# Lambda's chain on GpSimd during attention, V turned by VectorE's block transposes, first loads and selectors in another order

### What does this kernel compute?

```python
def layer(x):                       # x: (2, 1024, 128) f32
    xn = layernorm(x)
    return x + attention(xn) + zones(xn)

def attention(x):                   # 16 subheads of 8 features, 8 values heads of 16
    q = rope(x @ Wq.T) * 8 ** -0.5
    k = rope_inverse_scale(x @ Wk.T)
    v = (x @ Wv.T).reshape(b, t, 8, 16)
    probs = softmax(einsum('bhtd,bhsd->bhts', q, k))        # 16 maps of 1024 x 1024 a batch
    lam = exp(sum(lq1 * lk1)) - exp(sum(lq2 * lk2)) + LAMBDA_INIT
    diff = probs[:, :, 0] - lam * probs[:, :, 1]            # pairs of subheads
    a = einsum('bhts,bhsd->bhtd', diff, v)
    a = a * rsqrt(mean(a * a) + 1e-5) * (1 - LAMBDA_INIT)
    return a @ Wo.T

def zones(x):                       # 3 of 8 zones for each batch element, 128 -> 512 -> 128
    w, picks = normalised_top3(softmax(tanh(mean_t(x) @ W1 + b1) @ W2 + b2))
    return sum(w[e] * (gelu(x @ Wa[e]) @ Wb[e]) for e in picks)
```

### What does the change do?

Lambda's chain leaves VectorE: GpSimd does it in two parts, ahead of its work of steps 13 and 61 of attention, with VectorE's reciprocal at step 29. V is no longer turned by TensorE: ScalarE copies its projection, VectorE turns 32x32 blocks, sixteen DMAs put them in place, and GpSimd copies them beside ones. The SyncE queue loads X's batch 0, the weights, the constants and X's batch 1 in this order; the strips come last on ScalarE's queue, and the selectors' copy stands behind batch 0's chunks. The quads of batch 0's first group go through all tiles with K's first half before the second. The second pair of strips is made in units 1 and 2 of the loop, and GpSimd's low halves of projections 2 and 3 stand behind the first two units' own. The warm-up has 27 matmuls for 30, and 4 for 2 behind `turn(1)`. V's ones are written by GpSimd for 1024 columns of the buffer, not for 4096. The diff, without declarations:

```diff
 ROT_BUFS = 6
-WARM_UP = 30
+WARM_UP = 27
 STEPS = SEQ // BANK * TB
...
 RING, B_PV = (4, 5, 7), 6
+def quad(t):
+    return (t % FC, t // FC) if t < TB else (t // 2, t % 2)
...
 PROJ_BANK = ((4, 5), (6, 0), (1, 4), (5, 6), (4, 5), (4, 5))
-STRIP_BANK = (0, 0, 7, 1)
+STRIP_BANK = (0, 0, 1, 1)
 V_BANK = (2, 3, 2, 3)
-ADD_AT, LOW_AT = (3, 4), (6, 8)
+ADD_AT, LOW_AT = (6, 7), (9, 11)
+V_LOADS = GB * (P // QUAD)
+VALUES_AT = (5, 13)
...
+        vB = rot[:, 2:4, :, :].rearrange("p m r t -> p (m r t)")
         k_scr = nc.dram_tensor("k_scr", (GROUPS, P, SEQ), F32, kind="Internal").ap()
...
         def _(sp):
-            for b in range(BATCH):
+            def x_load(b):
                 sp.dma_start(X[:, b * TB:(b + 1) * TB, :],
+            x_load(0)
+            sp.dma_start(w_in[:], wqkv).then_inc(w_arr, 16)
+            sp.dma_start(cst[:], consts).then_inc(c_in, 16)
+            x_load(1)
             for kind in range(2):
...
             raw_next(2)
+            sp.wait_ge(vb_done, CHUNKS)
+            sp.sem_inc(sp_waited, 1)
+            for a in range(GB):
+                for q in range(P // QUAD):
+                    rows, feats = slice(QUAD * q, QUAD * (q + 1)), slice(QUAD * a, QUAD * (a + 1))
+                    sp.dma_start(V1[rows, 2 * SEQ:].rearrange("p (n j) -> p n j", j=P)[:, :, feats],
+                                 vB[feats, :].rearrange("p (n q j) -> p n q j", n=TILES, q=P // QUAD)[:, :, q, :]).then_inc(v_in, 16)
             max_rows(0)
...
             rope_low(0)
+            pool.wait_ge(pick_done, 2)
             rope_low(1)
             rope_add(3)
-            rope_low(2)
             wa_zone(0)
-            rope_low(3)
             wb_zone_low(0)
                 h_low(n)
-                if n == 1:
+                if n < 2:
+                    rope_low(2 + n)
+                if n == 3:
                     wa_zone(1)
...
                 pool.sem_inc(pool_waited, 1)
-                nc.gpsimd.tensor_copy(Vg[:, par].rearrange("p a h d -> p (a h d)"),
-                                      V1[:, bass.ts(i, TB * 2 * QUAD)]).then_inc(vg_done, 1)
-            pool.wait_ge(v_out, CHUNKS)
+                if i < 2:
+                    nc.gpsimd.memset(Vg[:, par].rearrange("p a h d -> p (a h d)"), 1.0).then_inc(ones_done, 1)
+                    pool.wait_ge(ones_done, i + 1)
+                nc.gpsimd.tensor_copy(Vg[:, par, :, :, 0:DV], V[:, i // GB, :, i % GB]).then_inc(vg_done, 1)
+            pool.wait_ge(v_in, 16 * V_LOADS)
             v_group(0, 0)
...
+            def lambda_first():
+                nl, ab = lt[:, 0:1], lt[:, 1:2]
+                pool.wait_ge(lam_exp, 1)
+                nc.gpsimd.tensor_scalar(nl, lam_e[:, 1:2], LAMBDA_INIT, lam_e[:, 0:1], ALU.subtract,
+                                        ALU.subtract).then_inc(lam_link, 1)
+                pool.wait_ge(lam_link, 1)
+                nc.gpsimd.tensor_scalar(ab, nl, -1.0, nl, ALU.mult, ALU.max).then_inc(lam_link, 1)
+                pool.wait_ge(lam_link, 2)
+                nc.gpsimd.tensor_scalar(ab, ab, 1.0, None, ALU.add).then_inc(lam_under, 1)
+            def lambda_second():
+                nl, cc, c2, nlc = (lt[:, k:k + 1] for k in (0, 2, 3, 4))
+                pool.wait_ge(lam_over, 1)
+                nc.gpsimd.tensor_scalar(cc, cc, LAMBDA_RANGE, 1.0, ALU.mult, ALU.min).then_inc(lam_link, 1)
+                pool.wait_ge(lam_link, 3)
+                nc.gpsimd.tensor_tensor(c2, cc, cc, ALU.mult).then_inc(lam_link, 1)
+                nc.gpsimd.tensor_tensor(nlc, nl, cc, ALU.mult).then_inc(lam_link, 1)
+                pool.wait_ge(lam_link, 5)
+                nc.gpsimd.tensor_scalar(epsc[:], c2, EPS, SQRT_LEAST, ALU.mult, ALU.max).then_inc(lam_link, 1)
+                nc.gpsimd.tensor_scalar(limit[:], c2, FLT_MAX, None, ALU.mult).then_inc(lam_link, 1)
+                nc.gpsimd.tensor_scalar(comb[:], cst[:, C_E0:C_E0 + 2 * QUAD], cc, None, ALU.mult).then_inc(lam_link, 1)
+                nc.gpsimd.tensor_scalar(comb_1[:], cst[:, C_E1:C_E1 + 2 * QUAD], nlc, None, ALU.mult).then_inc(lam_link, 1)
+                pool.wait_ge(lam_link, 9)
+                nc.gpsimd.tensor_tensor(comb[:], comb[:], comb_1[:], ALU.add).then_inc(comb_done, 1)
             for s in range(ALL_STEPS):
+                if s == LAMBDA_AT[0]:
+                    lambda_first()
+                if s == LAMBDA_AT[2]:
+                    lambda_second()
                 if s % 4 == 1 and 4 <= s // 4 < 4 + TILES:
...
         def _(act):
-            act.dma_start(cst[:], consts).then_inc(c_in, 16)
-            act.dma_start(w_in[:], wqkv).then_inc(w_arr, 16)
-            act.dma_start(h[0:QUAD, 0, :], strips).then_inc(sel_in, 16)
             for dst, src in ((w1_in, w1), (b1_in, b1), (w2_in, w2), (b2_in, b2), (lam_in, lam), (wo_in, wo)):
                 act.dma_start(dst[:], src).then_inc(s_in, 16)
+            act.dma_start(h[0:QUAD, 0, :], strips).then_inc(sel_in, 16)
             act.wait_ge(fills, 1)
...
             def values_turn(c):
                 act.wait_ge(vt_ps, c + 1)
-                if c >= 2:
-                    act.wait_ge(v_done, c - 1)
-                nc.scalar.activation(vT[:, c % 2, :], ps[:, V_BANK[c], :], ACT.Copy).then_inc(vt_done, 1)
-            def values_out(c):
-                act.wait_ge(v_done, c + 1)
-                for k in range(FC):
-                    last = nc.scalar.activation(
-                        V[:, c // CB * GB:(c // CB + 1) * GB, (c % CB) * FC + k, :, 0:DV],
-                        ps[:, V_BANK[c], k * P:(k + 1) * P].rearrange("p (g h d) -> p g h d", g=GB, h=2), ACT.Copy)
-                last.then_inc(v_out, 1)
+                nc.scalar.activation(zT[:, c * BANK:(c + 1) * BANK], ps[:, V_BANK[c], :], ACT.Copy).then_inc(vt_done, 1)
             act.wait_ge(c_in, 16)
-            act.wait_ge(sel_in, 16)
-            nc.scalar.activation(sel[:].rearrange("p k m -> p (k m)"), h[0:QUAD, 0, :], ACT.Copy).then_inc(sel_done, 1)
             root(0)
             xn_high(1)
+            act.wait_ge(sel_in, 16)
+            nc.scalar.activation(sel[:].rearrange("p k m -> p (k m)"), h[0:QUAD, 0, :], ACT.Copy).then_inc(sel_done, 1)
             root(1)
...
             nc.scalar.activation(lt[:, 6:7], eps[:], ACT.Gelu_apprx_tanh).then_inc(warm, 1)
-            act.wait_ge(fills2, 1)
-            act.wait_ge(fill_out, 64)
-            values_out(0)
+            values_turn(2)
             strip_evacuate(1)
-            values_out(1)
-            values_turn(2)
             values_turn(3)
             rope_high(3)
-            values_out(2)
...
                 act.wait_ge(hs_free, H_BUFS + sum_steps(c))
+                if c == 0:
+                    act.wait_ge(vb_done, CHUNKS)
                 nc.scalar.activation(zT[:, c * BANK:(c + 1) * BANK], ps[:, c, :], ACT.Copy).then_inc(z_out, 1)
             wb_zone(0)
-            strip_evacuate(2)
             for n in range(UNITS):
                 gelu(n)
-                if n == 0:
-                    values_out(3)
-                if n == 1:
-                    strip_evacuate(3)
+                if n in (3, 4):
+                    strip_evacuate(n - 1)
                 if n in LOW_AT:
...
             def reduce_slot(t, k):
-                tile, sh, j = t // 2, t % 2, PLACE[k]
+                (tile, sh), j = quad(t), PLACE[k]
                 dve.wait_ge(slot_made[j], t + 1)
...
             rotary(3)
-            reduce_slot(0, 0)
-            reduce_slot(0, 1)
             rotary(4)
-            reduce_slot(0, 2)
-            reduce_slot(0, 3)
+            for k in range(GJ):
+                reduce_slot(0, k)
             rotary(5)
-            def lambdas():
-                nl, ab, cc, c2, nlc = (lt[:, k:k + 1] for k in range(5))
-                dve.wait_ge(lam_exp, 1)
-                link(nc.vector.scalar_tensor_tensor(nl, lam_e[:, 1:2], LAMBDA_INIT, lam_e[:, 0:1],
-                                                    ALU.subtract, ALU.subtract))
-                link(nc.vector.tensor_scalar(ab, nl, -1.0, None, ALU.mult))
-                link(nc.vector.tensor_tensor(ab, ab, nl, ALU.max))
-                link(nc.vector.tensor_scalar(ab, ab, 1.0, None, ALU.add))
-                link(nc.vector.reciprocal(cc, ab))
-                link(nc.vector.tensor_scalar(cc, cc, LAMBDA_RANGE, 1.0, ALU.mult, ALU.min))
-                link(nc.vector.tensor_tensor(c2, cc, cc, ALU.mult))
-                link(nc.vector.tensor_scalar(epsc[:], c2, EPS, SQRT_LEAST, ALU.mult, ALU.max))
-                link(nc.vector.tensor_scalar(limit[:], c2, FLT_MAX, None, ALU.mult))
-                link(nc.vector.tensor_tensor(nlc, nl, cc, ALU.mult))
-                link(nc.vector.tensor_scalar(comb[:], cst[:, C_E0:C_E0 + 2 * QUAD], cc, None, ALU.mult))
-                nc.vector.scalar_tensor_tensor(comb[:], cst[:, C_E1:C_E1 + 2 * QUAD], nlc, comb[:],
-                                               ALU.mult, ALU.add).then_inc(comb_done, 1)
```

(78 more changed lines are left out.)

### What does the profiler show before the change?

How to read it: one execution, slowest core, us unless ns; L and a number is a source line. 1 busy time by engine, 2 the same in 40 slices (tenths; PEclk the granted TensorE clock), 3 DMA queues, 4 the chain that set the end, 5 groups by cost and what they waited for, 6 DMA issues and landing times.

```text
span 427.6 us, 7728 instructions
## 1 busy us (share of the span) xinstructions
PE 412.2 (96%) x2750; PEld 191.0 (45%) x2750; DVE 383.8 (90%) x737; ACT 344.1 (80%) x459; POOL 146.1 (34%) x179
## 2 busy tenths in 40 slices
PE   8998999999999999999999999999999999999996
PEld 6664566566665333333333333333333333335544
DVE  4989999999999899999999999999999999888575
ACT  2787765675654799889899989989999999989993
POOL 4159998988863500111020110120103303420000
PEclk9999999999999999999999999999999999999999
DMA  9726760400000060020002054000000000000003
GB/s 268 304 92 208 264 231 22 138 13 1 3 0 2 16 233 2 4 98 4 2 1 101 1 129 71 3 2 2 3 2 2 3 0 3 2 3 2 2 2 100
DMA packets 21872, 24.95 MB, mean 58 GB/s; under 512 B 11818, under 2 KB 16106, under 8 KB 21578
## 3 DMA queue, kind: packets, MB, share of 16 engines
q1 hardware_dynamic: 21096, 23.60, 17.5%
q10 hardware_dynamic: 738, 0.86, 0.8%
HBM read 14.49 MB, written 8.65 MB: 54 GB/s over the span
## 4 chain that ended last, share of the span: by engine, by line
PE 74%; DVE 11%; ACT 7%; issue 5%; DMA 1%; POOL 1%; ACTq 0%
PE ps L1395 21%; PE ps L1358 16%; PE ps L1248 13%; ACT E L809 6%; DVE part_max L924 6%; PE ps L1320 4%; PE ps L1173 3%; PE ps L1175 3%; PE ps L1174 3%; PE ps L1386 3%; PE ps L1321 2%; PE ps L1322 2%; PE ps L1376 2%; DMA X<-in_x 1%; PE ps L1350 1%
## 5 line engine op out<-in xcount | busy, mean ns | idle before, releaser
L924 DVE TENSOR_REDUCE part_max<-ps 128x1 f32<-128x512 f32 x512 | 320.6, 681 | 21.9 <-PE ps L1248 15.0
L809 ACT ACTIVATE E<-ps 128x1024 f32<-128x1024 f32 x256 | 245.3, 1029 | 29.3 <-PE ps L1358 25.9
L1395 PE MATMUL ps<-E,Vg 128*32 128x512 f32 x896 | 119.3, 604 | 0.0
L1248 PE MATMUL ps<-K,Q 32*128 32x512 f32 x384 | 104.2, 463 | 1.4 <-DVE part_max L924 1.1
L1358 PE MATMUL ps<-Q,K 32*128 32x512 f32 x320 | 70.8, 489 | 2.1 <-ACT E L809 1.4
L559 POOL TENSOR_TENSOR hL<-h,hH 128x512 fp32r<-128x512 f32 x48 | 61.4, 1288 | 13.1 <-ACT hH L769 11.2
L1358 PEld LDWEIGHTS ps<-Q,K 32*128 32x128 f32 x320 | 28.6, 181 | 82.7 <-ACT E L809 72.3
L767 ACT ACTIVATE h<-ps 128x512 f32<-128x512 f32 x48 | 28.8, 601 | 33.6 <-PE ps L1175 25.1
L1248 PEld LDWEIGHTS ps<-K,Q 32*128 32x128 f32 x384 | 44.4, 182 | 23.9 <-DVE part_max L924 19.3
L610 POOL TENSOR_TENSOR U<-AT,rsum 128x256 f32<-128x256 f32 x15 | 9.3, 623 | 102.4 <-DVE rsum L1060 102.4
L1248 PE MATMUL ps<-xnL,xnH 32*128 32x512 f32 x128 | 41.8, 454 | 0.9 <-DVE part_max L924 0.7
(11 more groups left out here) (171 smaller groups left out, 418.0 us busy)
## 6 DMA issues: line engine op xcount, KB each, us to landing
K<-k_scr SPq DMA_DIRECT2D x5, 512.0 KB, 3.8
Q<-q_scr SPq DMA_DIRECT2D x5, 512.0 KB, 7.1
tab<-in_tables SPq DMA_DIRECT2D x2, 1024.0 KB, 10.0
wa_raw<-in_wa SPq DMA_DIRECT2D x6, 256.0 KB, 2.9
wb_raw<-in_wb SPq DMA_DIRECT2D x6, 256.0 KB, 3.2
Q<-max_turned SPq DMA_DIRECT2D x80, 2.0 KB
X<-in_x SPq DMA_DIRECT2D x2, 512.0 KB, 7.0
k_scr<-V SPq DMA_DIRECT2D x2, 512.0 KB, 10.9
```

What stands on the lines that cost most here:

```text
L809: nc.scalar.activation(E[:, par, 2 * jj:2 * jj + 2, :].rearrange("p j t -> p (j t)"), ps[:, 2 * jj:2 * jj + 2, :].rearrange("p j t -> p (j ...
L924: nc.vector.tensor_reduce(part_max[:, tile // FC % 2, j * FC + tile % FC, sh:sh + 1], ps[:, SLOT_BANK[x], :], AX.X, ALU.max).then_inc(slot ...
L1248: mm(ps[:, SLOT_BANK[x], :], Qs[g % KQ_BUFS][strip(j), tile % TB * P:(tile % TB + 1) * P], Ks[g % KQ_BUFS][strip(j), sh * BANK:(sh + 1) * ...
L1395: last = mm(ps[QUAD * j:QUAD * (j + 1), B_PV, :], Vg[:, par, st, j // 2, :], E[:, s % 2, k, :], start=(st == 0), stop=(st == TB - 1), skip ...
```

### How fast was the old version?

| what | value |
|---|---|
| median of 3 runs | 430.75 us (429.91 to 432.21) |
| the profiled execution's own time | 429.37 us |
| its span | 427.6 us |
| TensorE (PE) busy | 412.2 us, 96% |
| VectorE (DVE) busy | 383.8 us, 90% |
| ScalarE (ACT) busy | 344.1 us, 80% |
| GpSimd (POOL) busy | 146.1 us, 34% |
| TensorE's share of the chain that ended last | 74% |

### What happened to the run time?

Change in run time: -0.43%.

Over twenty runs each, the kernel after takes 428.24 us (427.81 to 429.81) and the kernel before 430.12 us: ratio 0.9957, interval 0.9945 to 0.9969, so 1.9 us faster where 4.4 were forecast. A result within 0.5% of before had been given a chance of 0.17. The execution profiled after took 429.14 us, span 427.4 us, TensorE busy 411.4 us, GpSimd 145.7 us.

The account below looks back on a forecast made before the run. TensorE, without idle time from 44 us to attention, was taken as the bound, so earlier starts are kept. Gains 1.3 + 1.9 + 1.2 + 0.8, costs 0.5 and 0.3; stated net 4.9, taken 4.4: 426.3 us, range 423.8 to 429.4.

Parts of the forecast that it names:

- X's load lands earlier: Start of the kernel: batch 0 alone at the queue's front lands 1 to 1.5 us sooner than 6.70 us; counted as 1.2 us.
- Lambda's chain costs TensorE 1.3 us: Ahead of the zones' loop: VectorE's chain, 34.87 to 41.73 us, delays the first row maxima; removing it saves some 1.3 us.
- the sixteen transposes: TensorE's transposes of V, in two runs of 1.03 us, go away: about 1.9 us saved.
- small gaps: Small idle gaps of TensorE between 20 and 40 us: about 0.8 us gained.
- None of GpSimd's work disappears: GpSimd, full from 44 to 56 us, keeps all its high/low work, only later; cost put at about 0.5 us.
- its low halves hold TensorE: In the zones' loop, GpSimd's low halves may hold the earlier TensorE: about 0.5 us lost.
- the transposes in the loop: VectorE's two block transposes of V inside the zones' loop: about 0.3 us lost.
- net 4.9: The prediction's stated total gain in us after its costs, of which it took 4.4 for the forecast time.
- Rival: late second loads and a full GpSimd: X's second batch and tables keep VectorE waiting, full GpSimd returns the loop's gain: about 431.5 us; no chance of its own.

### Why was the prediction wrong?

The main cause of the measured outcome: the earlier first loads put TensorE 1.5 us ahead in the zones' loop, and they alone, put into the kernel before with the warm-up and selectors' copy that go with them, took 428.13 us against 428.24 for the whole change. What the rest of the change, above all Lambda's chain and the turning of V, frees on top is real, 3.85 us, and 3.7 us are spent again in the zones' loop by where the change puts other work, above all the second pair of strips: with these and GpSimd's two low halves put back ahead of the loop the kernel took 426.3 us.

The lead in what follows is how much earlier than in the kernel before TensorE starts the second product of a unit of that loop, of which an undisturbed one takes 2.02 us.

Point by point:

- *X's load lands earlier, 1.2 us.* Right, too small. It landed at 4.93 us instead of 6.70, TensorE's first projection began at 12.48 instead of 14.11, and the load order alone kept a lead of 1.5 us through the loop.
- *Lambda's chain costs TensorE 1.3 us, the sixteen transposes 1.9, small gaps 0.8: 4.0 us.* Right in sum, less so in its parts. With the strips ahead of the loop, as before, the lead at unit 4 was 5.34 us, that is 3.85 more than the loads alone: 2.12 of it was there at unit 0, where 2.7 were forecast, and 1.74 came at unit 1, where the wait on Lambda's chain had stood, for 1.3. The two do not simply add up: with Lambda's chain back on VectorE in the changed kernel TensorE idled 3.88 us, its lead at unit 1 was 0.60 us, less than with the loads alone, the clock fell to half, and the kernel took 436.9 us. So with the chain in place nothing of what the turning of V frees was left at unit 1; the turning of V was not put back by itself. The chain's length is partly GpSimd's doing: in the kernel before three operations with two 128x1 inputs took 1.03, 1.13 and 1.25 us, and each ended within 0.02 us of a GpSimd operation that it ran beside, while one with a single input took 0.15 us beside such an operation. The Trainium skill, "SBUF — State Buffer", section "Who interferes with whom", says that a VectorE instruction with two inputs in SBUF contends with a GpSimd instruction that reads SBUF; the trace agrees.
- *None of GpSimd's work disappears, it is only put later, and its low halves hold TensorE for about 0.5 us; the transposes in the loop cost 0.3.* This is the step that failed. It priced what stays in the loop at 0.8 us, and the measured sum is 3.7: 5.34 us of lead without the move of the strips, less 2.10 for the move, 0.21 and 0.31 in units 7 and 15, and 1.07 in units 11 to 13, leaves 1.65.
  - The 2.10 us had no term at all, though the diff shows the strips going from ahead of the loop, where TensorE had gaps for them (they cost 0.55 us there), to behind units 1 and 2, where it has none: each lengthened the way to the next unit from 2.02 to 2.88 us. ScalarE's copy of the second strip came after a wait of 1.22 us and held up unit 5's Gelu, which cost another 0.92.
  - The 1.07 us are GpSimd's. Its margin, the time from the end of a unit's low half to TensorE's second product of that unit, was 2.40 us at unit 5 and 1.45 at unit 11 in the kernel before, 1.95 and 0.05 in the kernel after. The changed order uses up 1.9 us of it between these units where the old one used 0.95: it puts two rotary additions and one low half there, the old one two low halves, and each takes 1.3 us. Its busy share shows nothing of this: from 60 to 70 us it is 9.80 us before and 9.81 after. With four rotary operations moved from units 6 to 11 to units 17 to 22 the loss was gone in both kernels that did it, while a zone's weights then came late, so those kernels took 433.6 and 432.6 us. It does not depend on how early the loop is: with Lambda's chain back the loop ran 8 us later than in the kernel after and lost the same between units 10 and 16. But the move of the strips has a share in it: with these ahead of the loop the margin at unit 5 was 2.57 us and the loss 0.44. So the move costs 2.8 us by the end of the loop (a lead of 4.45 us without it, 1.65 with it).
  - The two transposes cost 0.21 and 0.31 us in place; 0.3 was forecast for both. With both cut to a block, 0.4 of this went away and GpSimd's loss grew by 0.2.
- *The sum.* 1.3 + 1.9 + 1.2 + 0.8 less 0.5 and 0.3 is 4.4; the "net 4.9" in the prediction is a slip, and its forecast of 4.4 is what its terms give. Measured in the same terms it is 1.5 + 3.85 less 3.7.
- *Rival: late second loads and a full GpSimd lead to 431.5 us.* Its first half did not come about: VectorE went from batch 0 to batch 1's statistics at 9.97 us without a wait for X. Its second half did in a small way, the 1.07 us.

What is open: of the 1.07 us, in what share the rotary additions and the low halves carry it, and whether four GpSimd operations late pay once both late zones' weights are loaded ahead of the store. The kernel with the strips ahead of the loop and GpSimd's operations spread as well was not tried. The lead of 1.65 us does not account for all of the 1.9 measured; the loads alone show the same, 1.5 of lead and 2.1 us of time against 430.26 us for the kernel before beside them.

### What carries over to other kernels?

Work that moves has two prices: what it frees where it stood and what it costs where it goes. The two strips cost 0.55 us in the gaps ahead of this saturated loop and 2.64 inside it, their full length and what the engines behind them waited; give every moved line of a diff its own term. Follow the lead unit by unit through both traces; a lead that shrinks in steps shows where to look, where the totals (411.4 for 412.2 us of TensorE) say nothing. For an engine that feeds the loop, follow its margin rather than its busy share.

### What did the runs show of the hardware?

- The granted clock fell with idle time of TensorE. It was 0.50 from 42 to 46 us, behind 3.88 us of idle, and 0.50 from 100 to 104 us, behind 2.86 us; behind 1.97 us of idle in another kernel it stayed full in the profiled execution. At 0.50 a matmul of 512 columns started every 0.43 us instead of 0.23, the levels of 1.2 and 2.4 GHz. The Trainium skill, "TensorE: Matmul & The Clock Gate", section "What's actually happening", has the same two levels. Such a wait costs far more than its length: the 3.88 us of idle time were followed by another 2.9 us lost, and around the 2.86 us the lead fell by 6.7 us in all.
- It also fell without a wait of that length, and not in every execution. All eight profiled kernels have a gap of 0.90 us where attention begins; behind it the clock fell in two of them (the kernel after and the one with the strips ahead of the loop) and not in the other six. The kernel after had 0.67 from 140 to 144 us there, where the kernel before had full clock, and at 177 us it was 0.23 us ahead instead of 1.65. Six of its twenty runs had a mean clock of at most 0.996 and took 429.14 to 429.81 us; the others took 427.81 to 428.97. The kernel before shows both kinds as well, with 0.996 or less in 12 of 19 runs of one series.
